# First tiles of the context experts reordered, passage loads moved, short chunk of the down products filled with zeros

### Which function is being tuned?

```python
def layernorm(x):                       # eps 1e-5, over the 512 features, no scale or shift
    return (x - mean(x)) / sqrt(var(x) + eps)

# 1. one of four context experts for each token, by its id (x is [4, 512, 512], ctx is [4, 512, 512])
expert = minimum(clip(ids, 0, 24999) // 6250, 3)
n = layernorm(x)
for e in range(4):
    g = silu(einsum('bsd,fd->bsf', n, ctx[e]))
    u = einsum('bsd,fd->bsf', n, ctx[e])
    y = einsum('bsf,df->bsd', g * u, ctx[e])
    attn = where(expert == e, y, attn)
x = x + attn

# 2. shared MLP (width 1408) plus top 2 of 8 routed experts (width 352, capacity 640)
h = layernorm(x)
gate, up = split(h @ shared_w_up_gate, [1408])
shared = (silu(gate) * up) @ shared_w_down
top, sel = top_k(h @ router, 2);  cw = softmax(top)
buf[e, pos] = h[token]                  # dropped where pos >= 640
gate, up = split(buf[e] @ w_up_gate[e], [352])
routed[token] += cw * ((silu(gate) * up) @ w_down[e])
out = x + shared + routed
```

### What was edited?

Five things are changed. (1) The permutation on TensorE comes after the first part of the context turns and no longer after the second. (2) The second tile's turned rows go to a buffer of their own, `h1_next`. (3) The turns of the next tile's rows and of the first gated tile stand ahead of the third pass of a running product in the first steps, and TensorE, ScalarE, VectorE and GpSimd take the first tiles in another order. (4) In the passage, `load_x1(2)` with its wait stands behind `load_x1(1)` and `load_h2_halves(3)`. (5) Rows 96 to 127 of the third chunk of the down operands are zeroed by GpSimd, and the down products take 128 rows of that chunk for each expert.

```diff
...
         h2_t = area_b[:, :].rearrange("p (b h k n) -> p b h k n", b=NB, h=2, k=KD)
 
         h1_t = area_b[:, 12288:13312].rearrange("p (h k m) -> p h k m", h=2, k=KD)
+        h1_next = area_b[:, 6144:7168].rearrange("p (h k m) -> p h k m", h=2, k=KD)
         a1_t = area_b[:, 13312:14336].rearrange("p (h k m) -> p h k m", h=2, k=KD)
         sh_u0 = area_b[:, 14336:16384].rearrange("p (g h k m) -> p g h k m", g=2, h=2, k=KD)
         pick2 = area_a[:, 0:2048].rearrange("p (j c) -> p j c", j=NT)
...
         s_g3, s_u3, s_sl3, s_mul3 = sem("gate3_ready"), sem("up3_ready"), sem("silu3_ready"), sem("gated3_ready")
         s_ah3, s_al3, s_d3, s_y3 = sem("a3_hi"), sem("a3_lo"), sem("down3_ready"), sem("rows3_ready")
         s_put = sem("rows3_stored")
+        s_zero = sem("short_chunk_zeroed")
 
         block = ctx.enter_context(nc.Block(no_gpsimd_drain=True))
 
...
             load_h2(2)
             hold(s_tt, 2 * BT)
             load_x1(0)
-            hold(s_tt, 3 * BT)
-            load_x1(2)
             hold(s_x1, GT)
             load_x1(1)
             load_h2_halves(3)
+            hold(s_tt, 3 * BT)
+            load_x1(2)
             hold(s_tt, 3 * BT + 1)
             load_x1(3)
 
...
             pool.wait_ge(s_tab1, 1)
             gather(0)
             gather(1)
+            gather(2)
             root1(0)
-            gather(2)
+            gather(3)
             root1(1)
-            gather(3)
             position_table()
+            root1(2)
             gather(4)
-            root1(2)
             gather(5)
+            root1(3)
             gather(6)
-            root1(3)
             gather(7)
             pool.wait_ge(s_tab1, 2)
             for i in range(GT):
...
                     pool.wait_ge(s_add, NBLK * BT - NT + t + 1)
                     pool.indirect_dma_start(of, bass.IndirectOffsetOnAxis(ap=tok_i[:, t:t + 1], axis=0),
                                             acc_tile(t), None, bounds_check=T - 1, oob_is_err=False).then_inc(s_out, 16)
+
+            def zero_rows(b, part):
+
+                pool.wait_ge(s_u, NBLK - NB + b + 1)
+                pool.memset(part.bitcast(F32), 0.0).then_inc(s_zero, 1)
 
             def pool_expert(e):
                 if e > 0:
...
                 pick_rows(w)
             load_g(0, range(CT))
             store_block(0)
+            zero_rows(0, dn_w[CH[2]:P, 0, 2])
             store_block(1)
+            zero_rows(1, dn_w[CH[2]:P, 1, 2])
             load_g(1, range(CT))
             store_block(2)
             store_block(3)
+            zero_rows(2, a3_t[CH[2]:P, 2])
             pool.wait_ge(s_out, 16 * NT)
             for e in range(E):
                 pool_expert(e)
...
                 act.wait_ge(s_m1, k + 1)
                 act.activation(gated[:, half], ps[:, bank, :], ACT.Silu).then_inc(s_sl1, 1)
 
-            def act_hi_h1(k):
+            def act_hi_h1(k, dst=h1_t):
                 act.wait_ge(s_t1, k + 1)
-                copy_hi(h1_t[:, HI], ps[:, 0, :].rearrange("p (k m) -> p k m", k=KD), s_hi1)
+                copy_hi(dst[:, HI], ps[:, 0, :].rearrange("p (k m) -> p k m", k=KD), s_hi1)
 
             def act_step(i):
                 if inside(i, 0, GT):
...
                 if inside(i, -2, GT - 2):
                     act_hi_h1(i + 2)
 
-            act_step(-2)
+            act_hi_h1(0)
             hi_ctx(EC * 2 - 1)
-            act_step(-1)
+            act_hi_h1(1, h1_next)
+            act_silu(0, 0, 2)
+            act_hi_a1(0)
             act_silu(1, 1, Z1_BANK)
-            act_hi_a1(0)
             act_hi_h1(2)
             for i in range(1, GT - 1):
                 act_step(i)
...
                 dve.tensor_scalar(h1, x_in(k), mv1[:, 0:1], rstd1[:, 0:1],
                                   ALU.subtract, ALU.mult).then_inc(s_h1, 1)
 
-            def lo_h1(k):
+            def lo_h1(k, dst=h1_t):
                 dve.wait_ge(s_hi1, k + 1)
-                copy_lo(h1_t[:, LO], ps[:, 0, :].rearrange("p (k m) -> p k m", k=KD), h1_t[:, HI], s_lo1)
+                copy_lo(dst[:, LO], ps[:, 0, :].rearrange("p (k m) -> p k m", k=KD), dst[:, HI], s_lo1)
 
             def lo_a1(k):
                 dve.wait_ge(s_hi2, k + 1)
...
             norm_x(0)
             stats_x(1)
             lo_h1(0)
-            lo_ctx(5)
             norm_x(1)
-            lo_ctx(6)
-            lo_ctx(7)
-            lo_h1(1)
+            for n in range(5, EC * 2):
+                lo_ctx(n)
+            lo_h1(1, h1_next)
             times_u(0)
             stats_x(2)
             lo_a1(0)
...
                                           ctx_raw[:, e, r, (k0 + k) * P:(k0 + k + 1) * P], ident[:, :])
                 mm.then_inc(s_ct, 1)
 
-            for n in range(2):
-                turn_ctx(n)
+            turn_ctx(0)
             pe.wait_ge(s_val1, 2)
             for j in range(NT):
                 if j % (NT // 2) == 0:
...
                 mm = pe.matmul(ps[:, 3, 256:256 + 2 * (GT + 1)], pick1[:, j, :], vals1[:, j].rearrange("p w c -> p (w c)"),
                                start=(j == 0), stop=(j == NT - 1))
             mm.then_inc(s_perm1, 1)
-            for n in range(2, EC * 2 - 1):
+            for n in range(1, EC * 2 - 1):
                 turn_ctx(n)
 
 
...
                     mm = pe.transpose(ps[:, bank, k * P:(k + 1) * P], src[:, k * P:(k + 1) * P], ident[:, :])
                 return mm
 
-            def by_ctx(bank, lhs, e, lo_ready, count):
+            def by_ctx(bank, lhs, e, lo_ready, count, between=None):
 
                 n = 0
                 for a, b in ((HI, LO), (LO, HI), (HI, HI)):
                     if a == LO:
                         after(pe, lo_ready, count)
+                    if between and n == 2 * KD:
+                        between()
                     for k in range(KD):
                         mm = pe.matmul(ps[:, bank, :], lhs[:, a, k, :],
                                        area_a[:, bass.ds(e * (2 * KD * D) + (b * KD + k) * D, D)],
...
                 after(pe, s_lo2, i)
                 turn(1, gated[:, 0]).then_inc(s_t2, 1)
 
-            def z_of(i, expert, bank=2):
+            def turn_h1(k):
+                after(pe, s_h1, k + 1)
+                after(pe, s_lo1, k)
+                turn(0, h1).then_inc(s_t1, 1)
+
+            def z_of(i, expert, bank=2, lhs=h1_t, between=None):
                 after(pe, s_hi1, i + 1)
-                by_ctx(bank, h1_t, expert, s_lo1, i + 1).then_inc(s_m1, 1)
-
-            def y_of(i, expert):
+                by_ctx(bank, lhs, expert, s_lo1, i + 1, between).then_inc(s_m1, 1)
+
+            def y_of(i, expert, between=None):
                 after(pe, s_hi2, i + 1)
                 after(pe, s_x1, i)
-                by_ctx(3, a1_t, expert, s_lo2, i + 1).then_inc(s_m2, 1)
+                by_ctx(3, a1_t, expert, s_lo2, i + 1, between).then_inc(s_m2, 1)
 
             def pe_step(i):
 
...
                 if inside(i, 0, GT):
                     expert = tile_expert(i)
                     turn_a1(i)
-                if isinstance(i, int) and i == -1:
-                    pe.wait_ge(s_ctl, next_expert * 2 + 3)
                 if inside(i, -1, GT - 1):
                     z_of(i + 1, next_expert)
                 if inside(i, -2, GT - 2):
-                    after(pe, s_h1, i + 3)
-                    after(pe, s_lo1, i + 2)
-                    turn(0, h1).then_inc(s_t1, 1)
+                    turn_h1(i + 2)
                 if inside(i, 0, GT):
                     y_of(i, expert)
 
             keep_warm(2, 3)
+            pe.wait_ge(s_tile, 1)
+            expert, next_expert = tile_expert(0), tile_expert(1)
+            turn_h1(0)
             turn_ctx(EC * 2 - 1)
-            pe.wait_ge(s_tile, 1)
-            pe_step(-2)
-            pe_step(-1)
-            next_expert, expert = tile_expert(1), tile_expert(0)
+            pe.wait_ge(s_ctl, expert * 2 + 3)
+            z_of(0, expert, between=lambda: turn_h1(1))
+            pe.wait_ge(s_ctl, 6)
+            pe.wait_ge(s_ctl, next_expert * 2 + 3)
+            z_of(1, next_expert, Z1_BANK, h1_next, lambda: turn_a1(0))
+            y_of(0, expert, lambda: turn_h1(2))
             pe.wait_ge(s_ctl, EC * 2 + 1)
-            z_of(1, next_expert, Z1_BANK)
-            turn_a1(0)
-            y_of(0, expert)
-            pe.wait_ge(s_h1, 3)
-            pe.wait_ge(s_lo1, 2)
-            turn(0, h1).then_inc(s_t1, 1)
             with pe.Fori(1, GT - 2) as i:
                 pe_step(i)
 
...
                 after(pe, s_dl, NJ + (e + 1) * NC)
                 for a, w in PASSES:
                     for c in chunks:
-                        mm = pe.matmul(ps[:, 2 + t % 4, :], a3_t[0:CH[c], c, a, t * P:(t + 1) * P],
-                                       dn_w[0:CH[c], e % 2, c, w, :], start=(a == LO and c == 0),
+                        mm = pe.matmul(ps[:, 2 + t % 4, :], a3_t[:, c, a, t * P:(t + 1) * P],
```

(3 more changed lines are left out.)

### Where does the old version spend its time?

One profiled execution on the slowest core, in us unless ns is written; L12 is line 12 of the kernel. 1 busy time (PEld: TensorE's weight loads), 2 busy tenths in 40 slices (PEclk: granted clock), 3 DMA queues, 4 the chain that ended last, 5 costly groups with the idle time before them and its releaser, 6 DMA issues.

```text
span 782.5 us, 12761 instructions
## 1 busy us (share of the span) xinstructions
PE 764.6 (98%) x3875; PEld 653.2 (83%) x3876; DVE 511.0 (65%) x930; ACT 227.7 (29%) x423; POOL 260.0 (33%) x341
## 2 busy tenths in 40 slices
PE   6899999989999999999999999999999999999997
PEld 5688888867788888888888888889999999999996
DVE  6788899964365777755454554786766666757632
ACT  4222333422121311112212122333443433433411
POOL 4655543300053000144433000075354343453432
PEclk9999999989999999999999999999999999999999
DMA  7362652590102101099998101257665755756422
GB/s 242 92 199 95 174 150 87 163 249 7 41 3 46 40 1 41 15 242 271 246 263 231 40 8 33 80 206 250 205 184 168 215 172 161 219 153 211 129 69 80
DMA packets 99185, 107.20 MB, mean 137 GB/s; under 512 B 20462, under 2 KB 76782, under 8 KB 99152
## 3 DMA queue, kind: packets, MB, share of 16 engines
q0 software_dynamic: 18896, 57.72, 23.4%
q1 hardware_dynamic: 80256, 49.07, 22.5%
HBM read 75.16 MB, written 35.28 MB: 141 GB/s over the span
## 4 chain that ended last, share of the span: by engine, by line
PE 92%; DVE 3%; DMA 3%; issue 1%; POOL 1%; ACT 1%; SPq 0%; DVEq 0%; POOLq 0%; ACTq 0%
PE ps L1409 29%; PE ps L1522 22%; PE ps L1440 15%; PE ps L1337 12%; PE ps L1535 10%; PE ps L1327 2%; DMA rows<-xh_rows 1%; PE ps L1451 1%; DMA acc<-in_ctx 1%; PE ps L1308 1%; DVE area_b L832 1%; DVE area_a L832 1%; DVE ps L940 1%; DMA acc<-in_x,get 0%; PE ps L1467 0%
## 5 line engine op out<-in xcount | busy, mean ns | idle before, releaser
L1409 PE MATMUL ps<-area_b,area_a 128*128 128x512 f32 x1032 | 244.3, 393 | 3.1 <-ACT area_b L644 3.1
L1409 PEld LDWEIGHTS ps<-area_b,area_a 128*128 128x128 f32 x1032 | 195.2, 190 | 44.9 <-ACT area_b L644 3.6
L1522 PE MATMUL ps<-area_a 128*128 (+5 forms) x1152 | 173.6, 308 | 0.0
L1522 PEld LDWEIGHTS ps<-area_a 128*128 128x128 f32 (+1 forms) x1152 | 168.2, 180 | 5.6
L1440 PE MATMUL ps<-area_a 128*128 128x512 f32 x528 | 127.0, 389 | 0.0
L1337 PE MATMUL ps<-area_a,area_b 128*128 x456 | 114.7, 400 | 3.1 <-ACT area_b L644 2.2
L1440 PEld LDWEIGHTS ps<-area_a 128*128 128x128 f32 x528 | 99.0, 188 | 21.0 <-DVE area_a L832 0.4
L1038 DVE TENSOR_TENSOR acc<-acc,ps 128x512 f32<-128x512 f32 x176 | 115.0, 683 | 0.0
L1070 DVE TENSOR_TENSOR gated<-gated,ps 128x512 f32<-128x512 f32 x44 | 30.2, 687 | 119.6 <-PE ps L1409 119.6
L1337 PEld LDWEIGHTS ps<-area_a,area_b 128*128 128x128 f32 x456 | 83.0, 188 | 21.0 <-issue 4.4
L1535 PE MATMUL ps<-area_b 128*128 (+2 forms) x360 | 88.8, 395 | 0.0
(11 more groups left out here) (162 smaller groups left out, 689.5 us busy)
## 6 DMA issues: line engine op xcount, KB each, us to landing
g_rows<-rows SPq DMA_DIRECT2D x160, 64.0 KB
rows<-g_rows POOLq DMA_DIRECT2D x40, 256.0 KB, 5.2
raw_u<-in_L_ffn_w_up_gate SPq DMA_DIRECT2D x32, 256.0 KB, 3.6
raw_u<-n_L_ffn_shared_w_up_gate SPq DMA_DIRECT2D x22, 256.0 KB, 3.4
acc<-in_ctx SPq DMA_DIRECT2D x4, 1024.0 KB, 9.3
acc<-xh_rows SPq DMA_DIRECT2D x4, 1024.0 KB, 5.4
raw_d<-in_L_ffn_w_down SPq DMA_DIRECT2D x16, 256.0 KB, 4.7
acc<-xh_rows SPq DMA_DIRECT2D x12, 256.0 KB, 4.9
```

The source lines that it names most:

```text
L1409: mm = pe.matmul(ps[:, g, :], weights[:, g, w, k, :], h2_t[:, b, m, k, :], start=(i == 0), stop=(i == 3 * KD - 1))
L1522: mm = pe.matmul(ps[0:m, g, 0:n], up_w[:, c, g, w, k, 0:m], g_t[:, e % 2, a, k, t0 * P:t1 * P], start=(i == 0), stop=(i == 3 * KD - 1))
```

### What were the times without the change?

| what | before |
|---|---|
| time, median of 3 runs | 784.27 us (783.53 to 785.34) |
| time of the profiled execution | 784.23 us |
| its span | 782.5 us |
| TensorE matmul busy | 764.6 us, 98% |
| TensorE weight load busy | 653.2 us, 83% |
| VectorE busy | 511.0 us, 65% |
| GpSimd busy | 260.0 us, 33% |
| ScalarE busy | 227.7 us, 29% |
| chain that ended last | TensorE 92%, VectorE 3%, DMA 3% |

### Faster or slower?

Change in run time: -0.87%.

The kernel after takes 777.29 us (median of 4 runs, 776.98 to 777.56) against 783.9 us for the kernel before beside it (783.39 to 785.34): ratio 0.9913, 95% interval 0.9895 to 0.993. That is 6.6 us faster, inside the forecast range and 2.5 us above the forecast of 774.8 us. The interval leaves out 1, so the gain is clear of noise.

What follows compares the result with a forecast made beforehand. TensorE does 98% of the span as work, so gains come only where it waits or runs slowly. Start, passage and down products: 784.3 - 2.4 - 6.1 - 1.0 = 774.8 us, range 771.5 to 778.5.

Steps and rivals of the forecast that it cites:

- one queue and two large loads: Passage to the shared MLP: moving two 1 MB loads issued ahead of the last layernorm block hides wait and lowered clock, 6.1 us.
- the start: Between 7 and 38 us: earlier permutation and gathers, own second-tile buffer, turns inside running products; 2.4 of 4.4 us waiting gained.
- The down products: Down products: filling 96 rows to 128 costs no time, may remove up to 1.8 us over 360 matmuls; 1 us counted.
- The forecast way to end slower: Passage: early load collides with last row stores, load put back delays third block's sums; about 787 us, chance of slower 0.02.

Runs made afterwards that it cites:

- run 233: Not a follow-up run: the words say that down products of 96 and 128 rows in turn take 233 ns for each matmul.

### Why was the prediction right, and where one term missed?

**The main cause: one queue and two large loads, as forecast.** In the passage to the shared MLP, TensorE waited 3.14 us for the last block of normalised rows and then ran 24 matmuls at a lowered clock, in 8.43 us instead of 5.48. The prediction put this down to two loads of 1 MB issued just ahead of that block, and counted 3.14 + 2.95 = 6.1 us. Between the end of the first tiles and the shared MLP the traces show 6.14 us gained: the block's first half is turned at 161.96 us and not at 167.31 (5.35 us sooner, where 3 to 5 was forecast for its landing), the wait is gone, and the same matmuls take 5.44 us in the chain. With the loads moved alone, in the kernel before, the time was 778.02 against 783.92 us, 5.9 us less, where the whole change gave 6.6. With one of the two loads left ahead of the block, the first half was turned at 163.11 us and 0.96 us of the wait stayed. That it was the order in the queue, and not a sharing of the engines, shows in the packets: before, the block was issued from 156.78 us on, and its first packet started at 162.38 us, when 989 of the 1024 packets of the two loads had started; in the kernel after it waited 0.95 us, and with one load left ahead 3.1 us. The Trainium skill, DMA: Bandwidth & Descriptors, section "Two DMAs through the same engine are not ordered", says that descriptors within one queue of one DMA engine start in order but are pipelined; these packets agree with the first half of that. The lowered clock was usual and not certain: of 17 more executions of the kernel before, 15 had a mean granted clock of 0.994 to 0.998 and took 782.62 to 786.07 us, and two had 0.999 and took 780.67 and 780.97 us, about 3 us less, which is what the prediction counted for it.

**The step that failed: the start, mis-sized at 2.4 us.** The prediction counted an earlier permutation as an earlier start of the gathers, by about a microsecond, and took 2.4 us in all from it, from turns inside running products and from the second tile's own buffer. The traces show 0.12 us. In three profiled executions with the old start the third gated turn came between 40.66 and 41.21 us, so the 41.09 us of the kernel after is no gain beyond their spread. The waits did fall by about 2.3 us, nearly as counted, but TensorE's own work at the start grew by as much: 3.60 for 2.07 us in the permutation, and 10.83 for 10.01 us in the 64 turns of the context weights, 2.35 us together. The prediction had not looked at how fast TensorE runs at that point. Before, 16 turns (transposes of 128x128 on TensorE) took 3.67 us, and the 16 small matmuls of the permutation then took 2.07. In the kernel after, with only 8 turns ahead of it and a pause of 0.49 us, the permutation took 3.60 us; the second turns, which the gathers wait for too, ran slowly behind it, and the first gather started at 15.66 us and no longer at 13.76.

Four runs show the pieces. With the permutation back behind the second turns and everything else of the change kept, the kernel took 775.33 us and the steady tiles began 2.4 to 2.95 us sooner than in the three profiled executions with the old start: the other parts of the new start do gain what was forecast or a little more, and the moved permutation took 2.83 us back in the profiled executions. With 12 turns of a constant tile filling TensorE's pause ahead of all this, the permutation in its new place took 2.15 us, the gather started at 13.27 us and the kernel took 774.93 us: it was the low clock that made the permutation long. With the same filling and the permutation in its old place the kernel took 773.55 us (773.34 to 774.35, against 774.22 to 776.76 in the new place). In the profiled executions the granted clock fell again to 0.50 between 13 and 15 us in the new place, while it stayed at 1.00 in the old one. Whether the place brought that fall is open, because the clock had also come up later in that execution, before the two programs part: 8 turns took the time of 16. What is shown is that the new place has no gain of its own: the permutation's operand is ready only at 9.2 us, and the second turns fit in the time until then when the clock is up.

A fourth run narrows this. With the first turns done twice, 16 turns went ahead of the permutation as in the old order and at the same times, and the permutation was slow all the same, 3.58 us, for 777.15 us in all. So when the clock comes up is not fixed by that work alone. The Trainium skill, TensorE: Matmul & The Clock Gate, section "What's actually happening", says that the same kernel can see its full clock sooner or later from run to run; these traces agree, with 2.00 and 3.58 us for the same 16 matmuls after the same 16 turns. With the pause unfilled and the permutation in its old place it took 1.95 to 2.50 us in all four profiled executions, and in the new place 3.58 and 3.60 us in both. That leans towards the place, but six executions do not settle how often each order meets the late clock. The 2.8 us is therefore the price in two executions; the medians, 777.29 and 775.33 us, differ by 2.0 us, were not taken side by side, and their ranges touch. So part of the miss, and of the measured 6.6 us, may be luck of the clock, which the prediction did not reckon with.

**The down products: 1 us, as counted, half of it hidden here.** The prediction allowed 1 us for the short chunk of 96 rows filled with zeros to 128. A group of nine matmuls takes 2.07 to 2.08 us in place of 2.10, and two groups one behind the other 4.11 in place of 4.20. The stretch from the first expert to the last full groups was 246.40 us before. It is 245.40 us in both kernels with the pause filled, 1.0 us less, but 245.95 us in the kernel after, where TensorE waited 0.33 us in the first expert; the other 0.22 us was not traced. That wait does not come from the zeroing: the kernel before with the moved loads alone has it too, at 0.17 us, and the kernels with the pause filled, which zero, do not. The zeroing on GpSimd held nothing up.

**The forecast way to end slower did not come.** The load sent out early (at 150.75 and no longer at 155.51 us) and the last stores of the tiles did not delay the block, which was issued at 156.66 us against 156.78, and the load put behind it held up no sum.

Together 0.12 + 6.14 + 0.45 us, and 0.1 at the end, make the 6.8 us between the two spans.

### What carries over to other kernels?

- When an engine waits for a load, look at what the same queue was given just before it. Order loads by when their data is needed, and count the lowered clock after the pause with the pause: here it was nearly half of the 6.1 us.
- Early in a kernel, read TensorE's speed from the duration of a repeated instruction before moving work ahead. Work moved into a stretch at the low clock can take nearly twice as long (3.60 for 2.07 us here) and hold back what waits for it, and an idle stretch ahead of it can be worth filling (777.29 to 774.93 us here, with 12 turns that compute nothing).
- Before an instruction is moved earlier, check when its own operands are ready: a place ahead of that moment only lets other work wait.

### What did the runs show of the hardware that was not expected?

- At the start the page's row of granted clocks shows full speed, but 8 turns of 128x128 take 1.97 us in the kernel after and 1.04 us at 22.76 us: the level has to be read from durations there, and a ratio of 1.9 fits 1.2 and 2.4 GHz.
- TensorE can be counted busy all the time and still lose its clock. With the pause filled and the permutation ahead, its granted clock fell from 1.00 to 0.50 in the stretch from 12 to 13 us after 16 matmuls of only 40 columns, with no pause longer than 0.5 us; that is the step from 2.4 to 1.2 GHz. With 16 turns ahead of the same permutation it stayed at 1.00, in one profiled execution of each.
- A load can hold its place in a queue without moving a byte: small packets (512 bytes) that were issued 1.3 us behind two loads of 1 MB began 5.6 us after their issue, when nearly all of the large ones had started. The engines had been nearly idle for the 4 us before the loads were issued (DMA share 0.03 from 151 to 155 us).
- Down products of 96 and 128 rows in turn run 233 ns for each matmul (2.10 us for nine), and with 128 rows in all of them 230 ns (2.07): more rows took no more time, and a little less.
